# A two-layer graph model on one core: row loading, batch norm with the second mixer, and the experts rearranged

### What is the reference?

```python
xn = _layernorm(x)                                   # layer 0: rows, then tables h of 4 relations
h = einsum('ni,rio->rno', xn, W)                     # and xn @ root, before any edge is summed
...
# layer 1: graph convolution with batch norm over the nodes, and the mixer, on the same xn
mean = jnp.mean(agg, axis=0); var = jnp.mean(jnp.square(agg - mean), axis=0)
gnn = (agg - mean) * jax.lax.rsqrt(var + BN_EPS) * gamma + beta
ga  = einsum('bhsd,bhde->bhse', q, kv)               # the kernel has folded wq, kv and wo into one matrix mx
x   = x + gnn + (ga @ wo.T + bo)
# layer 1 feed-forward: 2 of 8 experts, chosen once from the mean of all rows
h = gelu(xf @ W1 + b1); y = h @ W2 + b2              # the two experts weighted by their shares
out = _layernorm(y + xf) * gamma + beta;  return x + out
```

### What was edited?

Rows are loaded in seven transfers, one for each group (the last in two), inside `edges_and_tables`, each with its semaphore. The mixer's weights are turned in that stage too, into one bank. Copies of the rows go out one group at a time. `batch_norm` and `mix1_main` become one stage, `batch_and_mix`: the variance is turned into columns before the power is taken, the mean goes into a constant row, rows are turned up to two groups ahead, and the column totals stay in one bank over all groups. `experts` turns the rows of the next group between its two products, VectorE carries the turned columns out, weights are awaited one set at a time, and rows are finished and stored by chunks. The loops over groups in both stages are written out. The diff, cut to its core:

```diff
-                for to, of in ((e_dst, a["dst"]), (e_t4, a["edge_type_4"]), (e_src, a["src"]), (e_t8, a["edge_type_8"])):
-                    sp.dma_start(to, of.rearrange("(p n) -> p n", p=EP)).then_inc(s_in, 16)
+                def rows_in(g):
+                    full = GT if g < NG - 1 else GT - 1
+                    at = g * GR
+                    sp.dma_start(group(c.xn, g)[:, 0:full, :], a["x"][at:at + full * P, :].rearrange("(t p) d -> p t d", p=P))\
+                        .then_inc(s_x[g], 16)
+                    if full < GT:
+                        sp.dma_start(c.xn[0:LAST, (NT - 1) * D:NT * D], a["x"][(NT - 1) * P:N, :]).then_inc(s_x[g], 16)
+
+                def rows_kept(g):
+                    sp.wait_ge(s_x[g], 16 if g < NG - 1 else 32)
+                    sp.dma_start(rows_of(c.x_d, g), group(c.xn, g)).then_inc(s_kept[g], 16)
+
+                def edges_in(n, to, of):
+                    sp.dma_start(to, a[of].rearrange("(p n) -> p n", p=EP)).then_inc(s_edges_in[n], 16)
+
+                rows_in(0)
+                edges_in(0, e_dst, "dst")
+                edges_in(1, e_t4, "edge_type_4")
+                for name, b, n in (("L0_mix_Wqkv", 0, 6), ("L0_mix_W1", 6, 2), ("L0_mix_W2", 8, 2)):
+                    sp.dma_start(nat[:, b:b + n, :], a[name].rearrange("(b p) i -> p b i", p=P)).then_inc(s_nat, 16)
+                rows_kept(0)
                 for h in range(KH):
                     sp.dma_start(w[:, h, 0:REL0 * D].rearrange("p (r o) -> p r o", r=REL0),
                                  W[0, :, h * P:(h + 1) * P, :].rearrange("r p o -> p r o")).then_inc(s_w, 16)
                     sp.dma_start(w[:, h, REL0 * D:], roots[0, h * P:(h + 1) * P, :]).then_inc(s_w, 16)
+                rows_in(1)
+                edges_in(2, e_src, "src")
+                edges_in(3, e_t8, "edge_type_8")
+                for g in range(2, NG):
+                    rows_in(g)
+                    if g == 3:
+                        rows_kept(1)
                 sp.dma_start(vecs[:, 2, :], a["L0_gnn_biases"][0:1, :].to_broadcast([P, D])).then_inc(s_vec, 16)
-                sp.wait_ge(c.s_x, 32)
-                for g in range(NG):
-                    sp.dma_start(rows_of(c.x_d, g), group(c.xn, g)).then_inc(s_kept[g], 16)
+                sp.wait_ge(s_wt_out, 5)
+                sp.dma_start(c.wt_d, wt).then_inc(s_wt_kept, 16)
                 for g in range(NG):
                     for k in range(GT):
                         t = g * GT + k
+                        if k == 1 and g + 2 < NG:
+                            rows_kept(g + 2)
...
                 prepare(0, 0)
+                for j in range(5):
+                    act.wait_ge(s_wt, j + 1)
+                    sc.copy(wt[:, :, j * D:(j + 1) * D], c.bank[5][:].rearrange("p (h o) -> p h o", h=KH)).then_inc(s_wt_out, 1)
...
                 def statistics(g):
+                    dve.wait_ge(s_x[g], 16 if g < NG - 1 else 32)
...
                 v.memset(less_one[:], -1.0).then_inc(s_one, 1)
-                dve.wait_ge(c.s_x, 32)
                 statistics(0)
-                statistics(1)
-                dve.wait_ge(s_vec, 16)
                 v.memset(below[:, 0:1], 0.0).then_inc(s_below, 1)
                 then(v.memset(same, 0.0))
-                dve.wait_ge(s_in, 64)
+                dve.wait_ge(s_edges_in[0], 16)
+                dve.wait_ge(s_edges_in[1], 16)
...
-                    if r in (1, 3):
-                        statistics(2 + r // 2)
+                    if r < 3:
+                        statistics(1 + r)
...
                 turn_chunk(0, 0)
+                pe.wait_ge(s_nat, 48)
+                for j in range(5):
+                    if j:
+                        pe.wait_ge(s_wt_out, j)
+                    for h in range(KH):
+                        for n in range(2):
+                            ins = nc.tensor.transpose(c.bank[5][:, (2 * h + n) * P:(2 * h + n + 1) * P],
+                                                      nat[:, 2 * j + n, h * P:(h + 1) * P], c.ident[:])
+                    ins.then_inc(s_wt, 1)
                 pe.wait_ge(s_w, 64)
...
-def weights0(nc, c, a, wt):
...
-def batch_norm(nc, c, a, scale):
-def mix1_main(nc, c, a, scale, mx, total):
+def batch_and_mix(nc, c, a, mx, total):
...
+                def turn(g):
+                    for n, (k0, m) in enumerate(CH):
+                        if 2 * g + n:
+                            pe.wait_ge(s_xt, 4 * g + 2 * n)
+                        for h in range(KH):
+                            for k in range(k0, k0 + m):
+                                at = (g * GT + k) * D + h * P
+                                ins = nc.tensor.transpose(c.bank[h][:, (k - k0) * P:(k - k0 + 1) * P], c.xn[:, at:at + P], c.ident[:])
+                            ins.then_inc(s_cols, 1)
+                def products(g):
+                    pe.wait_ge(s_xt, 4 * g + 4)
+                    for n, b in enumerate(Y_BANKS):
+                        if g:
+                            pe.wait_ge(s_added, 4 * (g - 1) + n + 1)
+                        for k in range(2 * n, min(2 * n + 2, GT)):
+                            for h in range(KH):
+                                ins = mm(c.bank[b][:, (k % 2) * D:(k % 2 + 1) * D], xts[g % 2][:, h, k * P:(k + 1) * P], mx[:, h, :],
+                                         start=(h == 0), stop=(h == KH - 1))
+                        ins.then_inc(s_y, 1)
+                def totals(g):
+                    pe.wait_ge(s_nrm, (g + 1) * GT)
+                    gate(pe, c)
+                    for t in range(g * GT, (g + 1) * GT):
+                        real = P if t < NT - 1 else LAST
+                        ins = mm(c.bank[7][:, 0:D], c.ones[0:real, :], c.xn[0:real, t * D:(t + 1) * D], start=(t == 0), stop=(t == NT - 1))
+                    ins.then_inc(s_tot, 1)
...
+                turn(0)
                 pe.wait_ge(s_own, 1)
+                for h in range(KH):
+                    ins = mm(c.bank[6][:, h:h + 1], own[:, h * P:(h + 1) * P], c.ones[:, 0:1], start=True, stop=True)
+                ins.then_inc(s_apart, 1)
+                turn(1)
+                pe.wait_ge(s_diag, KH)
+                for h in range(KH):
+                    ins = mm(c.bank[4][:, h * P:(h + 1) * P], c.ones[:], diag[:, h, :], start=True, stop=True)
+                ins.then_inc(s_scale, 1)
                 for g in range(NG):
+                    products(g)
+                    if g + 2 < NG:
+                        turn(g + 2)
+                    if g > 1:
+                        totals(g - 2)
+                totals(NG - 2)
+                totals(NG - 1)
...
+                def normal(g):
+                    act.wait_ge(s_pow, 4 * (g + 1))
+                    act.wait_ge(s_joined, g + 1)
+                    gate(act, c)
+                    for t in range(g * GT, (g + 1) * GT):
+                        x = slice(t * D, (t + 1) * D)
+                        nc.scalar.activation(c.xn[:, x], c.res[:, x], ACT.Identity, bias=shift[:, t:t + 1], scale=rs[:, t:t + 1])\
+                            .then_inc(s_nrm, 1)
+                columns_out(0)
+                columns_out(1)
+                for g in range(NG):
+                    if g + 2 < NG:
+                        columns_out(g + 2)
+                    normal(g)
...
+                p.tensor_tensor(root[:], wide[:], c.pow7[:, 0:KH], ALU.pow).then_inc(s_root, 1)
...
+                v.tensor_scalar(wide[:], c.bank[6][:, 0:KH], 1.0 / N, EPS, ALU.mult, ALU.add).then_inc(s_wide, 1)
+                dve.wait_ge(s_root, 1)
+                then(v.tensor_tensor(root[:], root[:], gamma[:], ALU.mult))
+                for h in range(KH):
+                    v.tensor_scalar(diag[:, h, :], c.ident[:], root[:, h:h + 1], None, ALU.mult).then_inc(s_diag, 1)
+                dve.wait_ge(s_scale, 1)
+                then(v.tensor_copy(scale[:], c.bank[4][:, 0:D]))
+                then(v.tensor_tensor(rest[:], mean[:], scale[:], ALU.mult))
+                then(v.tensor_tensor(rest[:], beta[:], rest[:], ALU.subtract))
+                over = lambda x: x[:].unsqueeze(1).to_broadcast([P, GT, D])
                 for g in range(NG):
+                    x, y = group(c.agg, g), group(c.res, g)
+                    v.tensor_tensor(x, x, over(scale), ALU.mult).then_inc(s_scaled, 1)
+                    v.tensor_tensor(y, y, over(rest), ALU.add).then_inc(s_shifted, 1)
+                    dve.wait_ge(s_shifted, g + 1)
+                    for n, b in enumerate(Y_BANKS):
+                        w = min(2, GT - 2 * n)
+                        z = tile_of(c.res, g, 2 * n, 0, w * D)
+                        dve.wait_ge(s_y, 4 * g + n + 1)
+                        gate(dve, c)
+                        v.tensor_tensor(z, z, c.bank[b][:, 0:w * D], ALU.add).then_inc(s_added, 1)
+                    dve.wait_ge(s_scaled, g + 1)
+                    dve.wait_ge(s_added, 4 * g + 4)
```

(197 more changed lines are left out.)

255 lines of the change are left out of this document (75 added, 180 removed).

### What did one profiled run look like?

How to read it: one execution, slowest core, us unless ns; L and a number is a source line. 1 busy time by engine, 2 the same in 40 slices (tenths; PEclk the granted TensorE clock), 3 DMA queues, 4 the chain that set the end, 5 groups by cost and what they waited for, 6 DMA issues and landing times. The chain is left out here.

```text
span 7095.5 us, 88458 instructions
## 1 busy us (share of the span) xinstructions
PE 5312.4 (75%) x19112; PEld 3472.8 (49%) x19112; DVE 4169.4 (59%) x14347; ACT 2900.4 (41%) x7232; POOL 4242.0 (60%) x4288
## 2 busy tenths in 40 slices
PE   5877777767777767777767777774988788863498
PEld 3444444444444444444446666662445555542365
DVE  5566666667777766666656666664335565554322
ACT  3344444434444445555545555551224444421132
POOL 1177777777777767777757766650017777754111
PEclk8999999989999999998989888887997887876799
DMA  5544444454445444444443333331443333320000
GB/s 191 175 130 133 134 135 134 124 149 145 146 146 146 146 140 144 141 141 136 141 121 111 105 104 103 102 89 54 140 134 106 105 106 105 106 78 2 15 16 21
DMA packets 480113, 815.43 MB, mean 115 GB/s; under 512 B 89583, under 2 KB 343875, under 8 KB 479383
## 3 DMA queue, kind: packets, MB, share of 16 engines
q0 software_dynamic: 200480, 548.02, 27.2%
q1 hardware_dynamic: 279156, 262.26, 11.4%
HBM read 613.78 MB, written 196.16 MB: 114 GB/s over the span
## 5 line engine op out<-in xcount | busy, mean ns | idle before, releaser
L672 POOL DMA_INDIRECT gnn_msg<-tables,row x4165 | 4021.1, 965 | 1617.3 <-issue 760.0
L738 PE MATMUL bank<-gnn_msg,gnn_hot 128*128 128x256 f32 x8330 | 2683.4, 434 | 692.7 <-issue 250.6
L738 PEld LDWEIGHTS bank<-gnn_msg,gnn_hot 128*128 128x128 f32 x8330 | 1591.2, 212 | 1663.6 <-issue 1373.5
L721 DVE TENSOR_TENSOR sums<-sums,bank 128x256 f32 x3332 | 1392.5, 418 | 1291.6 <-PE bank L738 915.0
L695 ACT ACTIVATE gnn_away<-iota,meta 128x128 f32<-128x128 f32 x1960 | 623.6, 390 | 476.5 <-PE bank L738 464.6
L841 PE MATMUL bank<-gnn_w,state 128*128 128x512 f32 x1176 | 656.1, 643 | 179.9 <-DVE sums L809 179.9
L704 ACT ACTIVATE gnn_hot<-gnn_away,meta,less 128x128 f32<-128x128 f32 x1568 | 646.4, 483 | 13.1
L681 DVE TENSOR_SCALAR gnn_hot<-iota,meta 128x128 f32<-128x128 f32 x1764 | 631.7, 359 | 1.9 <-PEq L228 1.9
L721 DVE TENSOR_TENSOR state<-state,bank 128x256 f32 x833 | 348.7, 419 | 388.8 <-PE bank L738 242.8
L858 ACT COPY state<-bank 128x512 f32<-128x512 f32 x294 | 171.1, 582 | 794.5 <-PE bank L841 793.7
L134 POOL TENSOR_TENSOR ve<-mv,eps 128x7 f32<-128x7 f32 x21 | 4.3, 207 | 787.9 <-DVE mv L128 693.9
(11 more groups left out here) (418 smaller groups left out, 6569.6 us busy)
## 6 DMA issues: line engine op xcount, KB each, us to landing
tables<-state SPq DMA_DIRECT2D x294, 256.0 KB
gnn_msg<-tables,row POOLq DMA_INDIRECT x4165
tables<-state SPq DMA_DIRECT2D x98, 512.0 KB, 3.0
tables<-gnn_msg SPq DMA_DIRECT2D x98, 256.0 KB, 2.2
state<-first_norm_columns SPq DMA_DIRECT2D x98, 128.0 KB, 3.2
state<-first_rows SPq DMA_DIRECT2D x98, 128.0 KB, 3.0
first_rows<-residual SPq DMA_DIRECT2D x7, 896.0 KB, 10.5
first_norm<-residual SPq DMA_DIRECT2D x7, 896.0 KB, 4.7
```

The lines of the kernel that those rows point to most:

```text
L672: self.nc.gpsimd.indirect_dma_start(out=self.msg[:, s, :], out_offset=None, in_=table, in_offset=bass.IndirectOffsetOnAxis(ap=self.rows[:, ...
L721: self.nc.vector.tensor_tensor(at, at, self.sums(n, s), ALU.add).then_inc(self.added, 1)
L738: self.nc.tensor.matmul(self.sums(n, s), self.hot[:, s, :], self.msg[:, s, :], start=True, stop=True).then_inc(self.summed, 1)
```

### What were the times without the change?

| what | value |
|---|---|
| median of three runs | 7092.65 us |
| the profiled execution's own time, and its span | 7097.39 us, 7095.5 us |
| busy share of the span: TensorE, VectorE, ScalarE, GpSimd | 75%, 59%, 41%, 60% |
| 0 to 37.5 us: data moved, granted TensorE clock | 241 GB/s, 0.97 |
| 37.5 to 72 us: data moved, granted TensorE clock | 267 GB/s, 0.50 |
| tables: from the first product to the last | 68.3 to 333.7 us, 4.3 us a tile where it runs on |
| batch norm and second mixer | 6374.25 to 6641.66 us |
| granted clock, 6340 to 6420 us and 6510 to 6600 us | 0.54 and 0.73 |
| mixer, TensorE in one group: transposes, products | 1.72 us, 6.31 us |
| mixer, VectorE: one addition from a bank of 512 columns | 0.69 us |
| last load for the experts lands | 6683.14 us |
| first product and end of the last product of the experts | 6692.67 us, 7071.50 us |
| granted clock, 6750 to 7071 us | 1.00 |

### What happened to the run time?

The edit saved 3.1% of the run time.

| | time, us |
|---|---|
| kernel before, four runs | 7086.1 to 7095.5, median 7092.68 |
| changed kernel, four runs | 6855.2 to 6880.0, median 6872.45 |
| ratio | 0.9687, 95% interval 0.9667 to 0.9708 |
| forecast | 6,858, range 6,825 to 6,895 |

What follows compares the result with a forecast made beforehand. TensorE was taken to pace the first stage's tiles and the experts, VectorE the mixer's groups. From 7,092.65 us, minus 34, 152 and 49 gave about 6,858 us, range 6,825 to 6,895.

Steps and rivals of the forecast that it cites:

- three independent savings: Both ends of the program: first stage minus 34 us, normalisation and mixer minus 152, experts minus 49; message stages keep their code.
- Mixer, forecast -152 us: Batch norm and second mixer: head 15, seven groups 88, tail 10 make 113 us for the 267 before.
- a power over 128x256: Batch norm: this operation costs 42.94 us; on 128x2 it should cost about one.
- groups that passed through the engines in series: Old mixer: a group returns every 30.6 us because its work goes through the engines one after another.
- a period of 12.5 us: New mixer: VectorE's passes, bank additions, statistics and gaps set 12.5 us per group, TensorE just under it.
- Experts, forecast -49 us: Expert stage: minus 20 us over group gaps, minus 20 by earlier products, minus 9 behind the last product.
- The groups: Experts: turning ahead leaves about 2.7 of 6.1 us in copies and transposes per group, minus 20 over six gaps.
- The start: Experts: products start after the first weights, near 6,673 instead of 6,692.7 us, minus 20.
- The end: Experts: a last chunk of three tiles shortens the 24 us behind the last product by 9.
- First stage, forecast -34 us: First table product starts near 31 instead of 68.32 us, behind about 5 MB of loads; net minus 34 us.
- gave back 3 us: First stage: 3 us of the saving deducted for rows that still load beside the table stores.
- The strongest way to be slower: Experts: denser products fall to the 1.2 GHz level, adding about 340 us, some 7,195 in all; chance of slower 0.03.

### Why the forecast held, and which terms were mis-sized

The forecast added three independent savings, 34 us in the first stage, 152 in batch norm and mixer and 49 in the experts, and came to 6,858 us; 6872.45 us was measured. The main cause of the 3.1% is the mixer. With that stage alone changed the kernel took 6938.64 instead of 7096.15 us, ratio 0.9773; batch norm and mixer went from 267.4 to 112.5 us.

**Mixer, forecast -152 us, measured -154.9.** The forecast named two things: a power over 128x256 that the stage waited for (42.94 us), and groups that passed through the engines in series (30.6 us each). Both were so. With such a power put back, the stage grew by 38.6 us. The forecast then let VectorE set a period of 12.5 us with TensorE just under it. VectorE's own period is 11.5 us, shown when ScalarE's order was changed; the changed kernel's mean of 12.8 came out near the forecast because two groups took 14.2 and 15.8 us. What held them was missed: ScalarE normalised a group before it copied the next turned columns, and that normalisation waited for GpSimd. Normalising one group later gave 11.5 to 11.6 us for all and 102.7 us for the stage. So the sum was right, but a period sized 1 us too long made up for a wait that nobody had seen, and that is luck. Which of the stage's other edits shortened the groups from 30.6 us (rows turned ahead, the scaling moved from GpSimd to VectorE, the normalising moved to ScalarE) was not run one by one.

**Experts, forecast -49 us, measured -51.7.** The forecast had three terms, and all three held. The groups: 50.99 instead of 54.61 us, 21.7 us over six gaps (forecast 20). Of the 2.8 us that still passed between the two products of a group, 1.30 are VectorE's two column copies, for which TensorE waited; with the next rows turned around the first half of the second product instead, a group took 49.76 us. The start: the first product came 7.4 us behind the load of the chosen expert's address, the first thing the stage does, instead of 26.2: 18.8 us (forecast 20). With all weights awaited again TensorE stood 11.7 us longer. The end: 13.8 us behind the last product instead of 24.0, 10.2 us (forecast 9).

**First stage, forecast -34 us, measured -27.5 in the profile.** This is the mis-sized term. The forecast put the first table product at 31 us, behind about 5 MB of transfers, and gave back 3 us for rows that load beside the table stores. The product came at 37.7 us; from there to the first gather of messages the changed kernel took 274.0 us, the kernel before 270.9. So the sum was off by the start, 6.7 us late, while the 3 us came out. The trace shows what held it: ScalarE copied out the mixer's five turned weights between the first group's two chunks. An earlier start would not have helped by itself, though. With the weights turned ahead of the rows the product started at 36.0 us, and after a stop the products still went on only at 58.5 us, as before. That stop is what the rows cost that load beside the stores. The first output was copied at 40.9 us, but SyncE issued its store at 49.3 us, behind the loads of the last groups of rows; ScalarE then waited for free output buffers until 57.9 us, and TensorE stood for 5.3 us. With the last three groups of rows loaded later the first store went out at 42.5 us, the products ran through, and the first gather came at 304.0 instead of 311.7 us; other profiles of the same first stage had 308.8 to 312.8, so this is worth 5 to 9 us. From the product to the first gather it now took 265.1 us, so the 3 us given back were too few by a factor of about three, and came out only because the kernel before was slow there as well (granted clock 0.77 from 58 to 90 us). Whether the stores waited for SyncE's turn or for the engines is not separated: from 34 to 58 us the DMA engines were busy throughout at 332 GB/s, and with the rows later still 95% at 310. On this rate the Trainium skill, "DMA: Bandwidth & Descriptors", section "Specifications", gives about 358 GB/s as one core's limit to memory; the stretch's mean of 332 lies under it, while single slices of 0.6 us show up to 430. For these short slices the measurement decides.

**The strongest way to be slower did not happen.** The forecast's strongest risk was that denser products lose the granted clock in the experts and fall to the 1.2 GHz level. They kept it: 1.00 of 2.4 GHz from 6484 to 6830 us in the experts, with TensorE busy 339.9 of 346 us, and 0.88 in the mixer instead of 0.72.

**What no term covered.** The message stages in between, the same code in both kernels, took 6026 to 6046 us in the profiles of this study, 6035.4 in the kernel before. The changed kernel's first profile was a short one (6026.2), and its time of 6855.23 lies 17 us under the median of 6872.45. A comparison of the two spans (-242 us) therefore overstates the gain; the runs give -222 us (7092.68 times 0.0313; 207 to 236 by the interval).

**What stays open.** The first stage alone is worth 16 us by the runs (9 to 23), and by its trace 27 us in the span and 30 at the first gather. The profile of that kernel was its fastest run of 12, so the missing part would lie in executions that no trace shows. That an earlier start makes the message stages longer is possible, but the profiles do not show it: they took 6026 to 6046 us with the earlier start (11 profiles, mean 6036.4) and 6035 to 6038 without it (3, mean 6036.1). Whether the lead of the late rows reaches the total is open too: added to the two edits in mixer and experts they gave ratio 0.9644 instead of 0.9648, with intervals wider than the 7 us in question.

### What carries over to other kernels?

Look first for a costly operation that stands alone between two stages, and give it the layout with the fewest columns: the power on 128x256 cost 43 us, on 128x2 0.7. When transfers are split so that work can start early, order them by need: 2.6 MB of rows issued ahead of the first stores cost 5 to 9 us at the first gather. In a pipeline over groups, an engine that copies for the next group and finishes the last one should copy first; that order was worth 9 us of 112.

### What did the runs show of the hardware?

In these traces GpSimd's small operations took longer beside some of VectorE's. A 128x7 multiplication took 1.98 us while VectorE added two 128x1792 tensors for 2.0 us, and 0.20 us in the last group, when VectorE had no such pass. It went the other way in the old mixer: seven normalising operations of VectorE took 9.52 us while GpSimd worked through passes of 128x1792, and 2.35 us in the last group, when GpSimd had nothing of that kind to do. The timeline of the kernel before:

```profile
6449.18 9.52 DVE L178 TENSOR_SCALAR mix_norm<-sums,mv,rs 128x256 f32 x7 [2.00 <-issue]
...
6633.16 2.35 DVE L178 TENSOR_SCALAR mix_norm<-sums,mv,rs 128x256 f32 x7 [1.99 <-issue]
```

The Trainium skill, "SBUF — State Buffer", section "SBUF: two separate sides", says that the two engines share a pair of ports that one of them holds for a whole instruction while the other waits. These four times agree with it, though no run here changed only that. GpSimd's power took 42.94 us for 256 columns (41.28 where it was put back), about 0.17 a column, 1.48 for 7 (0.21 each) and 0.73 for 2. Behind a stop of TensorE the granted clock was lower for a while: from 58.5 to 70 us of the changed kernel, after 5.3 us without a product, it was 0.66, and from 70 to 82 us 1.00.
